# A graph network of four layers: layout and first projection in one stage, and other orders between the passes

## The chip, the cores and the metric

The kernel runs on one core of a Trainium2 chip. The metric is the time of one execution on the device in microseconds (us), median of several. A core has five engines with instruction streams of their own: PE (TensorE, matrix products and transpositions into PSUM), DVE (VectorE), ACT (ScalarE), POOL (GpSimd, which here issues the gathers) and SP (SyncE, which here issues plain DMAs). They meet only at semaphores, and at a barrier of all engines between two stages.

## The reference

6250 nodes with 256 features each pass four layers over the same 106250 edges, which are sorted by destination. Every layer ends in `x = layernorm(x + layer(x))`. The layers are a graph attention of 4 heads of 64 channels, a perceptron over summed neighbours, two attentions in a row, and a sum over relation-specific transforms.

```python
def layer0(x):                       # attention; layer 2 runs this twice, relu between
    x_lin = (x @ W).reshape(N, H, C)
    alpha = leaky_relu(a_src[src] + a_dst[dst])     # plus one loop per node
    ex = exp(alpha - segment_max(alpha, dst)[dst])
    alpha_n = ex / (segment_sum(ex, dst)[dst] + 1e-16)
    return segment_sum(x_lin[src] * alpha_n[:, :, None], dst).reshape(N, H * C) + bias
def layer1(h):
    z = (1.0 + eps) * h + segment_sum(h[src], dst)
    z = relu(z @ W1 + b1) @ W2 + b2
    return relu(layernorm(z + h) * gamma + beta)
def layer3(h):
    transformed = einsum('ni,rio->rno', h, weight)  # 16 relations
    return segment_sum(transformed[rel_type, src] * norm, dst)
```

## The kernel before, in words

The nodes form 49 blocks of 128, and these 7 groups of 7 (GROUP, GROUPS). The edges are walked in 879 tiles of up to 128 edges, each tile for one block of destinations, in 59 batches of up to 15 tiles. Two arrays stay in SBUF all the time: `g.X`, the nodes' features, 128 x 49 x 256, and `g.sums`, 128 x 49 x 268, which a pass sums into.

`graph_layers` runs a list of stages. Its order is: the layout of the walk (`lay_out_walk`, L104), the load of the nodes (`load_nodes`, L394), the first projection (`project`, L571); then five passes over the edges, with a stage behind each. A pass gathers, tile by tile, the rows of 128 sources from DRAM with POOL's indirect DMAs, and PE multiplies them by a matrix of ones and zeros that DVE makes, which adds them up by destination. Passes 1, 3 and 4 are attentions (`aggregate_attention`, L609: gather at L714, ACT's scalings at L815), passes 2 and 5 plain sums (`aggregate`, L1027). Behind the passes stand `finish_attention` (L1267, three times, each with other extras), `perceptron` (L1436, behind pass 2) and `last_norm` (L1618, behind pass 5).

The stages between the passes all go group by group, with loops that are counted on the engines:

- Layout: POOL gathers the tiles' edges as rows; DVE works out seven tables from them (L308 to L371), held in the space of `g.X`; PE turns each table in 7 tiles (L263), and ACT puts the turned tiles in place (L276). A second block makes two rows of gates. Only then is `g.X` free for the nodes.
- Projection (class at L429, used in three stages): SP copies a group of the input from SBUF to a buffer `y_in` (L476); per block PE transposes it in 2 pieces (L505), ACT copies the result (L523), PE multiplies (L513), ACT takes out 260 and 8 columns (L532, L535); SP stores a group of 938 KB to the table that the next pass gathers from. DVE prepares the weights first and splits the scores at the end.
- `finish_attention`: for a group DVE alone does the work, on 1792 columns at a time: the node's own row times its weight (L1413), plus the sum (L1416), times one over the denominator (L1417), plus the bias (L1418), added to `g.X` (L1426), and then a layer norm (`Norm`, L1120: statistics L1139, aggregation L1143, ACT's square root L1158, application L1152). The second one has a ReLU and the projection of the next attention in place of the norm; the third has the norm and `Transform` (L1162), the 16 relation matrices for every block: transposition L1222, 64 products per block L1239, ACT's 8 copies of 512 columns L1261, two stores.
- `perceptron`: DVE makes z (L1584), PE transposes it (L1495) and multiplies twice (L1505, L1515), ACT copies between (L1539, L1546, L1556), DVE does two layer norms and the terms between, and PE and ACT do the projection of the group before last.

A semaphore wait holds up everything behind it on the same engine, so that the order in which ACT's instructions are written decides what waits for what.

## Time and profile before

| | us |
|---|---|
| median of 3 runs (7237.25 to 7242.47) | 7241.6 |
| the profiled execution | 7239.65 |
| its span | 7237.7 |
| its mean granted TensorE clock, as a share of full speed | 0.759 |
| layout, load and first projection | 229.2 |
| five passes: 1146.5, 1112.5, 1135.5, 1135.7, 1112.6 | 5642.8 |
| first, second, third finishing stage | 146.1, 165.3, 725.8 |
| perceptron | 256.4 |
| last norm | 72.1 |

The stages are told apart in the trace by the barriers, and the table's lengths are the distances between them. Over the whole span PE is busy 63%, DVE 61%, ACT 43% and POOL 58%. These shares are means over stages of different kinds: POOL has no work outside the layout and the passes, and PE has none in the first and the last of the stages between.

### The profile page before, as it was taken

What the parts mean: (1) busy time and instruction counts of PE and PEld (TensorE: products, weight loads), DVE (VectorE), ACT (ScalarE), POOL (GpSimd) and SP (SyncE); (2) the same over time, 40 slices, a digit from 0 to 9 for tenths busy, and PEclk for the clock granted to TensorE, in tenths of its full rate; (3) what the DMA queues carried; (4) which work ended last, traced back from release to release, by engine and by line L of the source; (5) the groups of instructions that cost most, each with busy time, mean ns of one, the idle gap of its engine ahead of it and who ended that gap; (6) DMA issues with size and microseconds to landing.
All of it is one profiled execution on the core that took longest, in us unless ns stands there. A gap on an engine that the chain in (4) does not pass through costs nothing. (4 is left out here: it accounts for less than half of the span.)

```text
span 7237.7 us, 97535 instructions
## 1 busy us (share of the span) xinstructions
PE 4566.9 (63%) x17068; PEld 3313.9 (46%) x17068; DVE 4409.2 (61%) x15255; ACT 3078.1 (43%) x11915; POOL 4199.4 (58%) x4426
## 2 busy tenths in 40 slices
PE   3677777424444457677777467777779996454543
PEld 2444444213333346454454345444458885333332
DVE  2588788864444457778777667787851102554546
ACT  1577777400000014688787357777743331000000
POOL 0577777347777730777777067777720004777774
PEclk9777777667777778777777777777789998766666
DMA  3455555333333321444444344444445444333333
GB/s 109 149 165 160 165 160 165 113 93 105 105 105 105 105 66 72 136 139 136 138 139 137 111 130 139 136 139 138 136 132 171 169 164 126 105 104 105 105 105 93
DMA packets 446514, 918.24 MB, mean 127 GB/s; under 512 B 83768, under 2 KB 270405, under 8 KB 446181
## 3 DMA queue, kind: packets, MB, share of 16 engines
q0 software_dynamic: 211632, 594.38, 29.6%
q1 hardware_dynamic: 234565, 320.40, 13.4%
q8 instruction: 105, 1.72, 0.1%
q14 instruction: 212, 1.74, 0.1%
HBM read 721.94 MB, written 168.54 MB: 123 GB/s over the span
## 5 line engine op out<-in xcount | busy, mean ns | idle before, releaser
L714 POOL DMA_INDIRECT sb_a_rows<-gat_rows,sb_src_rows x2637 | 2517.1, 955 | 1457.9 <-issue 1258.2
L815 ACT ACTIVATE sb_a_rows<-sb_a_rows,sb_a_ex 128x65 f32<-128x65 f32 x10548 | 2546.9, 335 | 5.7
L785 PE MATMUL ps_a_psum<-sb_a_rows,sb_a_onehot 128*128 128x268 f32 x5274 | 2003.8, 528 | 392.1 <-DVE sb_a_onehot L827 215.6
L1073 PE MATMUL ps_a_psum<-sb_a_rows,sb_a_onehot 128*128 128x256 f32 x3516 | 1058.0, 469 | 1315.3 <-DMA sb_a_rows<-node_rows,sb_src_rows 738.8
L785 PEld LDWEIGHTS ps_a_psum<-sb_a_rows,sb_a_onehot 128*128 128x128 f32 x5274 | 1230.6, 255 | 922.1 <-DVE sb_a_onehot L827 643.1
L1073 PEld LDWEIGHTS ps_a_psum<-sb_a_rows,sb_a_onehot 128*128 128x128 f32 x3516 | 813.0, 241 | 1560.4 <-issue 1332.1
L1060 POOL DMA_INDIRECT sb_a_rows<-relation_rows,sb_rel_rows x879 | 833.5, 948 | 1024.6 <-ACTq L1050 757.1
L1104 DVE TENSOR_TENSOR sb_sums<-sb_sums,ps_a_psum 128x256 f32 x1758 | 735.3, 418 | 764.2 <-PE ps_a_psum L1073 745.8
L1060 POOL DMA_INDIRECT sb_a_rows<-node_rows,sb_src_rows x879 | 832.2, 947 | 447.3 <-issue 267.4
L846 DVE TENSOR_TENSOR sb_sums<-sb_sums,ps_a_psum 128x268 f32 x2460 | 1053.0, 428 | 36.4 <-PE ps_a_psum L785 22.5
L827 DVE TENSOR_SCALAR sb_a_onehot<-sb_iota_f,sb_place 128x128 f32<-128x128 f32 x2637 | 801.4, 304 | 37.1 <-issue 35.7
L1239 PE MATMUL ps_rel_py<-sb_rel_w,sb_rel_xt 128*128 128x256 f32 x3136 | 685.9, 379 | 0.0
L1239 PEld LDWEIGHTS ps_rel_py<-sb_rel_w,sb_rel_xt 128*128 128x128 f32 x3136 | 593.0, 190 | 78.8
L758 PE MATMUL ps_a_pnode<-sb_scores,sb_a_turned 128*128 x2655 | 351.3, 192 | 435.8 <-issue 382.8
L758 PEld LDWEIGHTS ps_a_pnode<-sb_scores,sb_a_turned 128*128 128x128 bf16 x2655 | 265.7, 101 | 594.6 <-issue 526.1
L1539 ACT ACTIVATE sb_mlp_zt<-ps_mlp_pt 128x256 f32<-128x256 f32 x49 | 18.1, 380 | 1153.1 <-PE ps_mlp_pt L1495 1152.8
L1158 ACT ACTIVATE sb_end_std<-sb_end_std 128x7 f32<-128x7 f32 x7 | 1.5, 208 | 1178.9 <-DVE sb_end_std L1145 1178.9
L1261 ACT ACTIVATE sb_rel_out<-ps_rel_py 128x512 f32<-128x512 f32 x392 | 234.1, 597 | 440.9 <-PE ps_rel_py L1239 440.9
L1088 DVE TENSOR_SCALAR sb_a_onehot<-sb_iota_f,sb_place,sb_edge_w 128x128 f32<-128x128 f32 x879 | 309.6, 353 | 175.6 <-issue 172.4
L810 ACT ACTIVATE sb_a_ex<-sb_a_alpha 128x124 f32<-128x124 f32 x177 | 54.2, 306 | 790.2 <-DVE sb_a_alpha L956 790.2
L1084 DVE TENSOR_SCALAR sb_a_onehot<-sb_iota_f,sb_place 128x128 f32<-128x128 f32 x879 | 268.0, 305 | 175.2 <-issue 172.2
L1413 DVE TENSOR_TENSOR sb_f_t<-sb_f_own_rows,sb_f_self_w 128x1792 f32<-128x1792 f32 x21 | 42.5, 2025 | 423.9 <-DMA sb_f_own_rows<-gat_rows 422.9
(192 smaller groups left out, 3392.0 us busy)
## 6 DMA issues: line engine op xcount, KB each, us to landing
relation_rows<-sb_rel_out SPq DMA_DIRECT2D x98, 1024.0 KB, 4.4
sb_a_turned<-edge_to_node SPq DMA_DIRECT2D x118, 480.0 KB
sb_a_rows<-gat_rows,sb_src_rows POOLq DMA_INDIRECT x2637
sb_a_places<-places_in_block SPq DMA_DIRECT2D x59, 480.0 KB
edge_to_node<-sb_a_turned SPq DMA_DIRECT2D x59, 480.0 KB
gat_rows<-sb_p_rows SPq DMA_DIRECT2D x21, 938.0 KB, 4.3
sb_f_own_rows<-gat_rows SPq DMA_DIRECT2D x21, 938.0 KB
sb_a_rows<-node_rows,sb_src_rows POOLq DMA_INDIRECT x879
```

What stands on the lines that cost most here:

```text
L714: pool.indirect_dma_start(out=G[:, q % SLOTS, k, :], out_offset=None, in_=g.table, in_offset=bass.IndirectOffsetOnAxis(ap=g.rows[:, q * K ...
L758: last = nc.tensor.matmul(p_node[:, k * 6 * HEADS:(k + 1) * 6 * HEADS], turned01[:, k * P:(k + 1) * P], g.scores[:, bass.ds(blk[k], 1), :, ...
L785: nc.tensor.matmul(p_sum[:, k % OHS, 0:ROW], onehot[:, k % OHS, :], G[:, b, k, :], start=True, stop=True).then_inc(summed, 1)
L815: last = act.activation(part, part, ACT.Copy, scale=ex[:, b, k * HEADS + h:k * HEADS + h + 1])
L827: dve.tensor_scalar(onehot[:, k % OHS, :], g.iota_f[:, :], g.place[:, bass.ds(s, 1)], None, ALU.is_equal)\
L846: dve.tensor_tensor(acc, acc, p_sum[:, k % OHS, 0:ROW], ALU.add)\
L1060: pool.indirect_dma_start(out=G[:, q % SLOTS, k, :], out_offset=None, in_=table, in_offset=bass.IndirectOffsetOnAxis(ap=rows[:, q * K + k: ...
L1073: nc.tensor.matmul(p_sum[:, k % OHS, 0:DIM], onehot[:, k % OHS, :], G[:, b, k, :], start=True, stop=True).then_inc(summed, 1)
L1084: dve.tensor_scalar(onehot[:, k % OHS, :], g.iota_f[:, :], g.place[:, bass.ds(s, 1)], None, ALU.is_equal)\
L1088: dve.tensor_scalar(onehot[:, k % OHS, :], g.iota_f[:, :], g.place[:, bass.ds(s, 1)], weights[:, bass.ds(s, 1)], ALU.is_equal, ALU.mult).t ...
L1104: dve.tensor_tensor(acc, acc, p_sum[:, k % OHS, 0:DIM], ALU.add)\
L1239: last = self.nc.tensor.matmul(self.p_y[:, n % self.BANKS, r * DIM:(r + 1) * DIM], self.xT[:, self.BUF[k], f * P:(f + 1) * P], self.w3[:, ...
```

## The change

All of it lies in the stages between the passes; `aggregate_attention` is as it was.

**The front.** Layout, load and first projection are one stage. The layout's scratch moves from `g.X` to `g.sums`, so that the nodes load into `g.X` early, in 8 DMAs on ACT's queue. PE and ACT follow one written order, `in_order`: 16 projected blocks, then each of the seven tables followed by one block, then each of the seven gates followed by two, then the rest. The first layer's bias is added to `g.X` by DVE in this stage.

```diff
+def lay_out_and_project(nc, sem, g, src, dst, etype, weight, x, W0, att_src, att_dst, bias):
...
+        room = flat(g.sums[:, :, :])
...
+        EARLY = 16
+        def in_order(table, gate, project):
+            n = 0
+            for n in range(EARLY):
+                project(n)
...
+            for a in range(NARR):
+                table(a)
+                project(EARLY + a)
+            for c in range(CHUNKS):
+                gate(c)
+                for k in range(2):
+                    project(EARLY + NARR + 2 * c + k)
+            for n in range(EARLY + NARR + 2 * CHUNKS, BLOCKS + 2):
+                project(n)
...
+                act.wait_ge(first_in, 16)
+                pr.load_weights(act)
+                for c in range(GROUPS):
+                    z = min((c + 1) * GROUP, BLOCKS - 1)
+                    act.dma_start(g.X[:, c * GROUP:z, :],
+                                  x[c * GROUP * P:z * P, :].rearrange("(b p) d -> p b d", p=P))\
+                        .then_inc(x_in[c], 16)
+                act.wait_ge(cleared, 1)
+                act.dma_start(g.X[0:LAST, BLOCKS - 1, :], x[(BLOCKS - 1) * P:NODES, :])\
+                    .then_inc(x_in[GROUPS - 1], 16)
+                act.wait_ge(pr.ready, 1)
+                in_order(table, gate, project)
...
+                for c in range(GROUPS):
+                    dve.wait_ge(pr.turned, (c + 1) * GROUP)
+                    dve.tensor_tensor(g.X[:, group_of(c), :], g.X[:, group_of(c), :],
+                                      bias_sb[:, :].unsqueeze(1).to_broadcast([P, GROUP, DIM]),
+                                      ALU.add).then_inc(biased, 1)
+                pr.split(dve)
```

**Shared pieces.** `Norm` falls into `spread` (DVE), `root` (ACT), `factors` (DVE) and `apply`, which is now ACT's; `Projection` transposes its input where it lies, without a copy, and can add a bias with a ReLU in ACT's copy; the own row's scaling can be ACT's; the plain pass takes the array to sum into: `g.sums` in pass 2, with only 256 of 268 columns cleared, and `g.X` itself in pass 5.

```diff
+    def apply(self, act, n, a, z, y):
+        act.wait_ge(self.coef_ok, n + 1)
+        for b in range(a, z):
+            last = act.activation(y(b), y(b), ACT.Identity, scale=self.inv[:, b:b + 1],
+                                  bias=self.shift[:, b:b + 1])
+        last.then_inc(self.applied, 1)
...
+    def turn(self, pe, n, y):
+        if n >= self.slots:
+            pe.wait_ge(self.copied, n - self.slots + 1)
+        for i in range(2):
+            last = self.nc.tensor.transpose(self.p_t[:, n % self.slots, i * P:(i + 1) * P],
+                                            y[:, i * P:(i + 1) * P], self.g.ident[:, :])
+        last.then_inc(self.turned, 1)
...
+        if bias is None:
+            act.activation(to, of, ACT.Copy).then_inc(self.copied, 1)
+            return
+        for i in range(2):
+            last = act.activation(to[:, i * P:(i + 1) * P], of[:, i * P:(i + 1) * P], ACT.Relu,
+                                  bias=bias[:, i:i + 1])
+        last.then_inc(self.copied, 1)
...
-                dve.memset(g.sums[:, :, :], 0.0)
...
+                if into is not g.X:
+                    dve.memset(into[:, :, 0:DIM], 0.0)
+                    dve.drain()
...
+                last = act.activation(self.T[:, c % 2, k, h * CH:(h + 1) * CH],
+                                      self.own_rows[:, c % 2, k, h * HC + 1:h * HC + 1 + CH],
+                                      ACT.Copy, scale=self.self_w[:, i:i + 1])
+        last.then_inc(self.scaled, 1)
```

**The three finishing stages** are three functions in place of one. All make the weights of all 49 blocks in one go. The first scales and applies the norm on ACT, with buffers for two groups. The second leaves the scaling on DVE. The third begins with a cut of 2 blocks and one of 5, and PE reads `g.X` directly.

```diff
+def finish_first(nc, sem, g, tag, guard):
...
+                act.wait_ge(at.weights_ok, 1)
+                for c in range(GROUPS + 2):
+                    if c < GROUPS:
+                        if c >= 2:
+                            act.wait_ge(summed, c - 1)
+                        at.scale_on_scalar(act, c)
+                    if c >= 2:
+                        ln.apply(act, c - 2, *cuts[c - 2], x)
+                    if 1 <= c <= GROUPS:
+                        ln.root(act, c - 1, *cuts[c - 1])
+            @block.vector
+            def _(dve):
+                w = Own(own)
+                at.weights(dve, w)
+                for c, (a, z) in enumerate(cuts):
+                    w.step(dve, at.average(dve, w, c))
+                    dve.tensor_tensor(g.X[:, a:z, :], g.X[:, a:z, :], at.value(c), ALU.add)\
+                        .then_inc(summed, 1)
+                    if c:
+                        ln.factors(dve, w, c - 1, *cuts[c - 1])
+                    dve.wait_ge(summed, c + 1)
+                    ln.spread(dve, w, a, z, x)
+                ln.factors(dve, w, GROUPS - 1, *cuts[GROUPS - 1])
...
+def finish_second(nc, sem, g, tag, guard, bias, next_bias, then):
...
+                for c, (a, z) in enumerate(cuts):
+                    if c >= 2:
+                        dve.wait_ge(pr.turned, (c - 1) * GROUP)
+                    at.scale_on_vector(dve, c)
+                    at.average(dve, w, c).then_inc(averaged, 1)
+                    if c == 0:
+                        pr.prepare(dve)
+                        dve.wait_ge(next_in, 16)
+                    dve.tensor_tensor(g.X[:, a:z, :], g.X[:, a:z, :],
+                                      next_sb[:, :].unsqueeze(1).to_broadcast([P, GROUP, DIM]),
+                                      ALU.add).then_inc(biased, 1)
+                pr.split(dve)
...
+def finish_third(nc, sem, g, tag, guard, rel):
...
+        cuts = [(0, 2), (2, GROUP)] + [(c * GROUP, (c + 1) * GROUP) for c in range(1, GROUPS)]
...
+                ln.root(act, 0, *cuts[0])
+                tr.copy_turned(act, 0)
+                for j in range(BLOCKS):
+                    if j in opens and opens[j] + 1 < len(cuts):
+                        n = opens[j] + 1
+                        ln.root(act, n, *cuts[n])
+                    if j + 1 < BLOCKS:
+                        tr.copy_turned(act, j + 1)
+                    tr.evacuate(act, j)
...
+                for n, (a, z) in enumerate(cuts):
+                    at.scale_on_vector(dve, n)
+                    w.step(dve, at.average(dve, w, n))
+                    dve.tensor_tensor(g.X[:, a:z, :], g.X[:, a:z, :], at.value(n), ALU.add)\
+                        .then_inc(summed, 1)
+                    dve.wait_ge(summed, n + 1)
+                    ln.spread(dve, w, a, z, x)
+                    ln.factors(dve, w, n, a, z)
+                    ln.apply_on_vector(dve, n, a, z, x, done)
```

**Perceptron and last norm.** z is written over the sums, `R` is held twice, and the loops are written out. ACT applies both norms, at the places that `norms` gives within the two layers of a later group.

```diff
+        Z = g.sums[:, :, 0:DIM]
...
+                    if c >= 2 and k == 2:
+                        ln1.root(act, c - 1, *span(c - 1))
+                    if c >= 2 and k == 4:
+                        ln2.apply(act, c - 2, *span(c - 2), x)
+                    if c >= 2 and k == 5:
+                        ln1.apply(act, c - 1, *span(c - 1), r)
+                    if c >= 2 and k == 8:
+                        ln2.root(act, c - 1, *span(c - 1))
...
+                for c in range(GROUPS - 2):
+                    layers(c + 2)
+                    project_group(c)
+                c = GROUPS - 1
+                ln1.root(act, c, *span(c))
+                ln2.apply(act, c - 1, *span(c - 1), x)
+                ln1.apply(act, c, *span(c), r)
+                project_group(c - 1)
+                ln2.root(act, c, *span(c))
+                ln2.apply(act, c, *span(c), x)
+                project_group(c)
...
+                    dve.tensor_tensor(rc, rc, with_b2[:, :, :], ALU.add).then_inc(added, 1)
+                    dve.wait_ge(added, c + 1)
+                    ln1.spread(dve, w, a, z, r)
+                    if c:
+                        ln2.factors(dve, w, c - 1, *span(c - 1))
+                    if c + 2 < GROUPS:
+                        make_z(c + 2)
+                    ln1.factors(dve, w, c, a, z)
+                    if c + 1 < GROUPS:
+                        with_bias(c + 1)
+                    dve.wait_ge(ln1.applied, c + 1)
+                    w.step(dve, dve.tensor_tensor(rc, rc, every(1), ALU.mult))
+                    w.step(dve, dve.tensor_tensor(rc, rc, every(2), ALU.add))
+                    dve.scalar_tensor_tensor(
+                        out=g.X[:, a:z, :], in0=rc, scalar=0.0, in1=g.X[:, a:z, :], op0=ALU.max,
+                        op1=ALU.add).then_inc(used, 1)
+                    dve.wait_ge(used, c + 1)
+                    ln2.spread(dve, w, a, z, x)
+                ln2.factors(dve, w, GROUPS - 1, *span(GROUPS - 1))
...
+                for c in range(GROUPS + 1):
+                    if c < GROUPS:
+                        ln.root(act, c, *cuts[c])
+                    if c:
+                        ln.apply(act, c - 1, *cuts[c - 1], x)
...
+                for c in range(GROUPS + 1):
+                    if c < GROUPS:
+                        ln.spread(dve, w, *cuts[c], x)
+                    if c:
+                        ln.factors(dve, w, c - 1, *cuts[c - 1])
```

The next rows are ACT's order in the front, before: every table in its turn, with nothing between (L276 is the copy of a turned tile).

```order
L276 ACT_TABLE_LOAD
L276 ACTIVATE sb_src_rows<-ps_w_p_tr 128x128 x6
L276 ACTIVATE sb_src_rows<-ps_w_p_tr 128x117
L276 ACTIVATE sb_rel_rows<-ps_w_p_tr 128x128 x6
L276 ACTIVATE sb_rel_rows<-ps_w_p_tr 128x117
L276 ACTIVATE sb_place<-ps_w_p_tr 128x128 x6
```

Now, at the 16th block and behind it (L341 is the copy of a turned tile; L608, L621 and L624 are the three of the projection):

```order
L608 ACTIVATE sb_p_yt<-ps_p_pt 128x256
L621 ACTIVATE sb_p_rows<-ps_p_py 128x4x65
L624 ACTIVATE sb_p_v<-ps_p_py 128x4x2
L341 ACTIVATE sb_src_rows<-ps_w_p_tr 128x128 x6
L341 ACTIVATE sb_src_rows<-ps_w_p_tr 128x117
L608 ACTIVATE sb_p_yt<-ps_p_pt 128x256
L621 ACTIVATE sb_p_rows<-ps_p_py 128x4x65
L624 ACTIVATE sb_p_v<-ps_p_py 128x4x2
L341 ACTIVATE sb_rel_rows<-ps_w_p_tr 128x128 x6
```

A block of the projection now stands between two tables on ACT, as it does on PE.

ACT's order in the perceptron, before, at steps 4 to 8 of a group's layers (`sb_mlp_zt`, `sb_mlp_ht` and `sb_mlp_out` are the three copies of a block, `sb_mlp_norm_std` the root):

```order
L1539 ACTIVATE sb_mlp_zt<-ps_mlp_pt 128x256
L1546 ACTIVATE sb_mlp_ht<-ps_mlp_ph,sb_mlp_b 128x128 x2
L1556 ACTIVATE sb_mlp_out<-ps_mlp_pz 128x256
L1546 ACTIVATE sb_mlp_ht<-ps_mlp_ph,sb_mlp_b 128x128 x2
L1556 ACTIVATE sb_mlp_out<-ps_mlp_pz 128x256 x2
L1157 REGISTER_ALU
L1158 ACTIVATE sb_mlp_norm_std<-sb_mlp_norm_std 128x7
```

Now, at the same place (`sb_mlp_r` takes the part of `sb_mlp_out`; L525 is the application of a norm, L511 the root):

```order
L1640 ACTIVATE sb_mlp_r<-ps_mlp_pz 128x256
L525 ACTIVATE sb_x<-sb_x,sb_mlp_n_shift,sb_mlp_n_inv 128x256 x7
L1623 ACTIVATE sb_mlp_zt<-ps_mlp_pt 128x256
L1631 ACTIVATE sb_mlp_ht<-ps_mlp_ph,sb_mlp_b 128x128 x2
L1640 ACTIVATE sb_mlp_r<-ps_mlp_pz 128x256
L525 ACTIVATE sb_mlp_r<-sb_mlp_r,sb_mlp_n_shift,sb_mlp_n_inv 128x256 x7
L1623 ACTIVATE sb_mlp_zt<-ps_mlp_pt 128x256
L1631 ACTIVATE sb_mlp_ht<-ps_mlp_ph,sb_mlp_b 128x128 x2
L1640 ACTIVATE sb_mlp_r<-ps_mlp_pz 128x256
L1631 ACTIVATE sb_mlp_ht<-ps_mlp_ph,sb_mlp_b 128x128 x2
L1640 ACTIVATE sb_mlp_r<-ps_mlp_pz 128x256 x2
L511 ACTIVATE sb_mlp_n_std<-sb_mlp_n_std 128x7
```

Two runs of 7 activations of 256 columns now stand among the copies that PE waits for.

DVE's order in the first finishing stage, before, a whole group (rows of registers and the other six of L1139 are left out):

```order
L1413 TENSOR_TENSOR sb_f_t<-sb_f_own_rows,sb_f_self_w 128x1792
...
L1416 TENSOR_TENSOR sb_f_t<-sb_f_t,sb_sums 128x1792
...
L1417 TENSOR_TENSOR sb_f_t<-sb_f_t,sb_f_den 128x1792
...
L1418 TENSOR_TENSOR sb_f_t<-sb_f_t,sb_f_bias 128x1792
...
L1426 TENSOR_TENSOR sb_x<-sb_x,sb_f_t 128x1792
...
L1139 BN_STATS sb_f_stats<-sb_x 128x6
...
L1143 BN_AGGR sb_f_mv<-sb_f_stats 128x2 x7
...
L1145 TENSOR_SCALAR sb_f_std<-sb_f_mv 128x7
...
L1148 RECIPROCAL sb_f_inv<-sb_f_std 128x7
...
L1149 SCALAR_TENSOR_TENSOR sb_f_shift<-sb_f_mv,sb_f_inv 128x7
...
L1152 TENSOR_SCALAR sb_x<-sb_x,sb_f_inv,sb_f_shift 128x256 x7
```

Now a group reads:

```order
L1240 TENSOR_TENSOR sb_f_t<-sb_f_t,sb_sums 128x1792
L1241 TENSOR_TENSOR sb_f_t<-sb_f_t,sb_f_den 128x1792
L1291 TENSOR_TENSOR sb_x<-sb_x,sb_f_t 128x1792
L516 RECIPROCAL sb_f_inv<-sb_f_std 128x7
L517 SCALAR_TENSOR_TENSOR sb_f_shift<-sb_f_mv,sb_f_inv 128x7
L501 BN_STATS sb_f_stats<-sb_x 128x6 x7
L504 BN_AGGR sb_f_mv<-sb_f_stats 128x2 x7
L506 TENSOR_SCALAR sb_f_std<-sb_f_mv 128x7
```

The first scaling, the bias and the application have left DVE, and the factors of a group stand within the next one.

## Rows read from the trace of the kernel before

**Rows 1.** Busy time by stage: stretch in us, length, engines (instructions), PEclk, DMA share, GB/s.

```profile
0.00:107.00 107.00, 38.07 (x113) 22.88 (x113) 33.97 (x86) 13.62 (x50) 16.57 (x31) 1.00 0.27 53
...
107.00:129.80 22.80, 0.00 (x0) 0.00 (x0) 0.27 (x1) 0.00 (x0) 0.00 (x0) 1.00 0.87 281
...
129.80:229.20 99.40, 65.44 (x294) 50.95 (x294) 6.95 (x17) 36.49 (x147) 0.00 (x0) 0.94 0.38 138
...
229.20:1375.70 1146.50, 817.02 (x2879) 532.06 (x2879) 925.53 (x3532) 867.08 (x3575) 843.34 (x879) 0.74 0.55 158
...
1375.70:1521.80 146.10, 0.00 (x0) 0.00 (x0) 120.76 (x245) 10.44 (x14) 0.00 (x0) 0.50 0.29 91
...
2634.30:2890.70 256.40, 177.52 (x980) 149.92 (x980) 173.25 (x394) 103.30 (x358) 0.00 (x0) 0.85 0.16 57
...
4026.20:4191.50 165.30, 71.56 (x294) 54.71 (x294) 86.20 (x94) 37.39 (x147) 0.00 (x0) 0.73 0.39 124
...
5327.20:6053.00 725.80, 689.67 (x3234) 605.34 (x3234) 120.79 (x245) 249.85 (x449) 0.00 (x0) 0.98 0.49 166
...
7165.60:7237.70 72.10, 0.00 (x0) 0.00 (x0) 55.10 (x176) 1.45 (x7) 0.00 (x0) 0.50 0.27 89
```

**Rows 2.** Timeline of POOL in the first pass: start, duration, instruction, count, idle before.

```profile
231.23 0.95 POOL L714 DMA_INDIRECT sb_a_rows<-gat_rows,sb_src_rows  x1 [0.30 <-issue]
```

**Rows 3.** Timeline of DVE and PE in layout and first projection.

```profile
43.67 1.56 DVE L308 CAST sb_x<-sb_w_rowi 128x2695 f32<-128x2695 int32 x1 [19.35 <-DMA sb_w_roww<-weight_table,sb_w_tid]
...
63.55 18.12 PE L263 MATMUL ps_w_p_tr<-sb_ident,sb_x 128*128 128x128 f32 x43
...
97.99 1.26 DVE L371 CAST sb_gates<-sb_w_along 128x885 bf16<-128x885 f32 x1 [0.76 <-issue]
...
145.16 1.06 PE L513 MATMUL ps_p_py<-sb_p_wx,sb_p_yt 128*128 128x264 f32 x4
...
146.27 1.06 PE L513 MATMUL ps_p_py<-sb_p_wx,sb_p_yt 128*128 128x264 f32 x4
...
168.78 1.97 PE L513 MATMUL ps_p_py<-sb_p_wx,sb_p_yt 128*128 128x264 f32 x4
```

**Rows 4.** Timeline of DVE in the first group of the first finishing stage.

```profile
1383.55 2.02 DVE L1413 TENSOR_TENSOR sb_f_t<-sb_f_own_rows,sb_f_self_w 128x1792 f32<-128x1792 f32 x1 [1.39 <-DMA sb_f_own_rows<-gat_rows]
...
1389.84 2.02 DVE L1418 TENSOR_TENSOR sb_f_t<-sb_f_t,sb_f_bias 128x1792 f32<-128x1792 f32 x1
...
1394.20 2.39 DVE L1139 BATCH_NORM_STATS2 sb_f_stats<-sb_x 128x6 f32 x7 [0.15 <-DVE sb_x L1426]
...
1396.73 0.58 DVE L1143 BATCH_NORM_AGGREGATE sb_f_mv<-sb_f_stats 128x2 f32<-128x6 f32 x7 [0.15 <-DVE sb_f_stats L1139]
...
1398.23 2.35 DVE L1152 TENSOR_SCALAR sb_x<-sb_x,sb_f_inv,sb_f_shift  x7
```

**Rows 5.** ACT's scalings: timeline, last batch of the first pass; whole span by line.

```profile
1364.39 8.73 ACT L815 ACTIVATE sb_a_rows<-sb_a_rows,sb_a_ex 128x65 f32<-128x65 f32 x36
...
L815 ACT ACTIVATE sb_a_rows<-sb_a_rows,sb_a_ex 128x65 f32<-128x65 f32 x10548 | 2546.9, 335 | 5.7
```

**Rows 6.** ACT by line in the first projection: total us, mean ns, idle before.

```profile
L523 ACT ACTIVATE sb_p_yt<-ps_p_pt 128x256 f32<-128x256 f32 x49 | 18.5, 391 | 58.8 <-PE ps_p_pt L505 58.6
L535 ACT ACTIVATE sb_p_v<-ps_p_py 128x8 f32 x49 | 9.0, 183 | 0.0
```

**Rows 7.** Timeline of PE: first transposition of the perceptron's third and fourth group.

```profile
2700.91 1.11 PE L1495 MATMUL ps_mlp_pt<-sb_ident,sb_mlp_z 128*128 128x128 f32 x4 [14.22 <-DVE sb_mlp_z L1584]
...
2731.39 0.65 PE L1495 MATMUL ps_mlp_pt<-sb_ident,sb_mlp_z 128*128 128x128 f32 x4
```

**Rows 8.** Timeline of PE: the first relation transposition.

```profile
5356.47 0.66 PE L1222 MATMUL ps_rel_pt<-sb_ident,sb_rel_x_in 128*128 128x128 f32 x2 [31.11 <-DMA sb_rel_x_in<-sb_x]
```

**Rows 9.** Loads of the relations' weights, line L1196.

```profile
DMA to landing us min/median/max: 11.9/14.6/17.3
```

**Rows 10.** Part 6 of the page: stores of a group's projected rows, KB, us to landing.

```profile
gat_rows<-sb_p_rows SPq DMA_DIRECT2D x21, 938.0 KB, 4.3
```

1135 lines of the change are left out of this document (540 added, 595 removed).

## The prediction

> **What bounds the kernel now.** I read first the table by stage [rows 1]. It falls into two kinds. The five passes take 1112.5 to 1146.5 us each, 5642.8 together (the first of them is in the rows), and in each POOL issues 879 gathers; one is busy 0.95 and follows the last after 0.30 [rows 2], and 879 x 1.25 = 1099. So POOL's cadence sets a pass, though DVE is busy 926 of 1147 us in the first. The other stages, 1595 us, are each bound by something else, and the change is in them alone. In the first finishing stage DVE is busy 120.8 of 146.1 and PE never; in the last norm DVE 55.1 of 72.1; in the perceptron nothing is full (PE 177.5, DVE 173.3, ACT 103.3 of 256.4), so a chain through several engines sets it; in the second finishing stage DVE's 86.2 and PE's 71.6 stand one behind the other in 165.3; in the third PE is busy 689.7 of 725.8; in the front, layout, load and projection are 107.0 + 22.8 + 99.4 = 229.2 in series, with PE idle through the load. Next I read unit times in the timelines [rows 3 to 7], then what PE waited for as the third stage begins [rows 8, 9].
>
> **Unit times.** A DVE operation on 1792 columns is 2.02, with the issue 2.05; seven statistics 2.39, seven aggregations 0.58, seven applications 2.35 [rows 4]. ACT: 8 columns 0.183, 256 columns 0.391 [rows 6], so 0.84 ns a column on 0.176; 36 scalings of 65 columns run in 8.73, 0.243 apart [rows 5]. A block of the projection is 1.11 from start to start, 146.27 - 145.16, while the same four products once take 1.97 in place of 1.06 [rows 3].
>
> The norm's application on ACT (256 columns, two pointers) isn't in the trace. Below: 0.29 apart, the copy's 0.391 less an overlap of 0.1, so 2.0 for seven. Above: no overlap, 0.60 each, 4.2. One pointer costs about 0.1 by the scalings (0.335 each by the line's mean [rows 5], against 0.176 + 0.055), so I take 0.50 apart and **3.5 for seven**; on DVE they cost 2.35.
>
> The Trainium skill, page ScalarE: Activation LUTs, section Rules for kernel authors, says to put multiply and add on VectorE and not on ScalarE. By rows it holds here per operation, 3.5 against 2.35. Its section What ACT_TABLE_LOAD costs prices such an activation at 186 ns + 0.833 a column + 93 a pointer, less 93 in a row: 3.4 to 3.5 for seven, the same sum.
>
> **Front, 229.2 to 134.** Removed: the wait for the layout before the nodes load, 22.8 of load, and the copies to `y_in`. The edge rows still arrive at 43.7 and are cast by 45.2 [rows 3]. PE can begin blocks at about 31, an estimate from the 22.8 us of load beside the gathers, and does 16 by 31 + 16 x 1.11 = 49. Then seven times a table, 7 x 0.42 (18.12 / 43 [rows 3]) + a block, 4.05: to 77. Seven gates with two blocks, about 3.0 each: to 98. DVE's casts behind the gates are 8.1 as before (97.99 to 106.1 [rows 3]), then seven bias additions 14.4, the split of the scores 3, barrier 1: 125. The last 12 blocks, 13.3, and their store, 4.3 [rows 10] with 1.5 around it, end at 118 beside that. If PE runs at 1.97/1.06 of these times, 16 blocks end at 64, tables at 99, gates at 120, and the stage at 147. The projection before had both block times though its mean granted clock was 0.94, and now PE waits between blocks for ACT. I take 134: **-95**, ends -104 and -82.
>
> **First finishing stage, 146.1 to 94.** DVE loses the first scaling, the bias and the application, and does 3 x 2.05 + 2.39 + 0.58 + 0.9 of small ones = 10.1 a group. ACT now has 28 scalings of 0.243 = 6.8, 3.5 and the root 0.2 = 10.5: ACT is the bound. Rows land at 7.8 (first operation at 1383.55 [rows 4], stage start 1375.7); two scalings 13.6; five groups x 10.5 = 52.5; DVE's tail 10.8; last application 3.5; store and barrier 5.5: 93.6. **-52**, ends -57 and -45. That ACT waits for its norm behind the next scaling costs nothing more, since both are in the 10.5.
>
> **Perceptron, 256.4 to 266.** The later groups' cycle before is 2731.39 - 2700.91 = 30.5 [rows 7]. Now ACT does, inside the layers of a group that PE feeds it, first the seven of the second norm of two groups back, then the seven of the first norm of one group back; the copies behind them on ACT wait, PE waits for those, and DVE waits for the first norm. Cycle: the layers' steps up to there 10.4 (five of nine steps in the 30.5 less the projection, an estimate), the applications 7.0, less 1.0 of overlap, 16.4; then DVE's multiply, add and maximum 3 x 2.05, statistics 3.2 and 0.2 = 9.6, during which the layers end; the root 0.2; the projection 9.7 (7 x 1.11 and a start of 2). Sum 35.9, 5.4 more. Against that the stage starts some 6 earlier (z needs only epsilon, not all the weights), and its first groups overlap better: the first projection ends at 85 of the stage against 97. Then 4 x 35.9 = 144 gives 229, and the tail, 7.2 of roots and applications, 10.1, 0.6, 3.5, 10.1, store 5.8 and waits 1, gives 266. **+10**. Ends: 2.0 a burst takes 3 off six cycles, -10; a slower clock of PE in the new gaps (granted mean 0.85 before [rows 1]) adds 15, +25. What speaks against the loss: two applications, 4.7 a group, leave DVE.
>
> **Second finishing stage, 165.3 to 84.** Gone: ReLU on DVE with its write-back and copy to `y_in`, and denominators group by group. DVE has 4 x 2.06 = 8.25 a group, 57.8; first rows at 6.5, an estimate a little under the 7.8 above, as they are asked for first; preparing the weights 4.3 (with the split of the scores it is DVE's 6.95 of the projection stage [rows 1]); less the last bias addition, which lies beside the projection, -2: 66.6. Last group's projection 7.8 + 1.5, store and barrier 5.5 and launch 2.5: 84. ACT's ReLU in two pieces, 0.60 in place of 0.39, lies under DVE's 8.25. **-81**, ends -88 and -70 (PE at 1.97 a block is 13.8 a group, above 8.25, if it lasts).
>
> **Third, 725.8 to 718.** PE's products stay, 49 x 14.0. First transposition at 5356.47 [rows 8], 29.3 into the stage; a first cut of two blocks could let it begin at 17, when the weights land (17.3 at most [rows 9]). But on ACT the root of the second cut stands ahead of the first block's copies out of PSUM, and comes at about 29, so that PE fills four banks and waits 5.5. **-8**, ends -13 and +2.
>
> **Last norm, 72.1 to 40.** DVE falls from 9.2 (2.05 + 2.39 + 0.58 + 2.35 and small ones, waits among them) to 3.9 a group: 1 + 27.5 + 3.5 + store and barrier 8 = 40. ACT's 3.7 a group is below. **-32**, ends -36 and -27.
>
> **Passes: 0.** Their gathers and table are the same. The clear of the sums that pass 5 loses lies beside its first gathers. Ends -5 and +10.
>
> **Sum.** -95 - 52 + 10 - 81 - 8 - 32 = -258. Span 7237.7 - 258 = 6979.7; the execution lies 1.95 over its span, and the median 1.95 over that execution: 6983.6, **6984**.
>
> **Rivals.**
> *ACT's new work is hidden* (0.17): bursts cost the low end. Perceptron -20, front at its warm end -9, finishing stage at DVE's 10.1 -3, last norm -2: 6950. For it: ACT is busy only 103 of 256 in the perceptron. Against: both bursts stand in a chain, not in ACT's slack.
> *PE's clock falls in the woven front and the gaps* (0.20): front +13, perceptron +15, second stage +3: about 7015. For it: blocks of 1.97 at 168.78; against: 0.94 granted in the same stretch. The Trainium skill, page TensorE: Matmul & The Clock Gate, section A second HAM failure mode: psum-queue depth-cycling, has a kernel whose short idles between groups made the clock swing and cost throughput; by it this rival would be the likeliest, and the trace agrees in part, in that both block times occur.
> *Slower than before* (0.01): the gathers' cadence. There are 4395; from 258 / 4395 = 0.059 us more each, that is from 1.31 us on in place of 1.25, it eats the gain, and at 1.32 the kernel takes about 7290. Nothing speaks for it but that tables are now written from other places of SBUF; the cadence is the same in all five passes.
> *The change doesn't do what it says* has no place: the order of the instructions shows it.
>
> **How the numbers follow.** Forecast 0.62. Its own range, from ends that are independent, is 6955 to 7010; to hold 8 in 10 with the two rivals, 6945 to 7025. A measurement tells 0.2%, 14.5 us, from no change. Faster needs more than 14.5 of the 258: the sum of every upper end, -82 - 45 + 25 - 70 + 2 - 27 + 10 = -187, still is. Faster 0.985, same 0.005, slower 0.01.
>
> **What would show it.** Passes within 1112 to 1147. In the front, 16 blocks before 50 and a stage of 125 to 147, with DVE's bias additions last. In the first finishing stage ACT all but full, 10.5 a group. In the perceptron 35.9 between later groups, PE waiting for ACT's copies behind L525. In the second stage DVE full at 8.25. In the third a wait of 5 on four full banks. I am wrong if an application is far from 0.50 on ACT, if PE's blocks stay at 1.97, or if the perceptron's cycle is below 30.

## The result, and the profile after

The changed kernel takes **6994.5 us** (median of four runs, 6990.8 to 6996.8), before 7242.0 in the same session: a ratio of 0.9659, 95% interval 0.9642 to 0.9676. The forecast was 6984, range 6945 to 7025. Its profiled execution has a span of 6990.8, 246.9 under the 7237.7 of before.

The busy time by stage of the kernel after, in the columns of [rows 1]: front, first pass, first finishing stage, perceptron, second and third finishing stage, last norm.

```profile
0.00:122.90 122.90, 84.33 (x407) 65.01 (x407) 52.21 (x116) 49.15 (x197) 16.54 (x31) 0.97 0.60 159
...
122.90:1270.40 1147.50, 826.39 (x2879) 541.90 (x2879) 922.99 (x3532) 867.00 (x3575) 846.04 (x879) 0.73 0.55 158
...
1270.40:1389.60 119.20, 0.00 (x0) 0.00 (x0) 68.94 (x146) 73.71 (x253) 0.00 (x0) 0.51 0.35 110
...
2500.90:2772.50 271.60, 186.97 (x980) 155.55 (x980) 139.06 (x303) 147.27 (x456) 0.00 (x0) 0.84 0.10 31
...
3906.00:3989.60 83.60, 59.32 (x294) 47.84 (x294) 66.05 (x56) 48.24 (x196) 0.00 (x0) 0.86 0.54 169
...
5124.40:5838.90 714.50, 690.57 (x3234) 605.87 (x3234) 102.32 (x210) 249.41 (x450) 0.00 (x0) 0.99 0.48 160
...
6951.50:6990.80 39.30, 0.00 (x0) 0.00 (x0) 23.35 (x119) 25.09 (x56) 0.00 (x0) 0.52 0.49 163
```

The first column after the stretch is its length. The engines' sums hardly moved: DVE lost 149 of 4409, ACT gained 140. What moved is the length of stages in which no engine was full.

| stage | before | after | change | forecast |
|---|---|---|---|---|
| front | 229.2 | 122.9 | -106.3 | -95 |
| first finishing stage | 146.1 | 119.2 | -26.9 | -52 |
| perceptron | 256.4 | 271.6 | +15.2 | +10 |
| second finishing stage | 165.3 | 83.6 | -81.7 | -81 |
| third finishing stage | 725.8 | 714.5 | -11.3 | -8 |
| last norm | 72.1 | 39.3 | -32.8 | -32 |
| five passes | 5642.8 | 5639.7 | -3.1 | 0 |
| sum | 7237.7 | 6990.8 | -246.9 | -258 |

The passes are as they were, stage by stage within 2.1 us, and POOL is busy 4199.5, before 4199.4.

**First finishing stage**, the one place that is far off. ACT's timeline in it: application to group 0, scaling of group 3, scaling of group 4.

```profile
1298.93 3.53 ACT L525 ACTIVATE sb_x<-sb_x,sb_f_shift,sb_f_inv 128x256 f32<-128x256 f32 x7
...
1310.18 2.02 ACT L1229 ACTIVATE sb_f_t<-sb_f_own_rows,sb_f_self_w 128x64 f32<-128x64 f32 x8 [7.61 <-DMA sb_f_own_rows<-gat_rows]
...
1327.97 2.26 ACT L1229 ACTIVATE sb_f_t<-sb_f_own_rows,sb_f_self_w 128x64 f32<-128x64 f32 x9 [7.46 <-DMA sb_f_own_rows<-gat_rows]
```

Seven applications take 3.53, 28 scalings 6.79, as forecast. But from the fourth group on ACT waits 7.5 us for own rows ahead of every scaling: the period is 1327.97 - 1310.18 = 17.8, not 10.5. ACT is busy 73.7 of 119.2.

**Second finishing stage.** The same kind of wait stands here, on DVE, ahead of the scaling of the fourth group:

```profile
3942.16 2.02 DVE L1219 TENSOR_TENSOR sb_f_t<-sb_f_own_rows,sb_f_self_w 128x1792 f32<-128x1792 f32 x1 [2.17 <-DMA sb_f_own_rows<-gat_rows]
```

The groups behind it wait 0.70, 0.39 and 0.17, some 3.4 us together. SP asks for each of these groups only behind a store of projected rows.

**Perceptron.** A cycle of the kernel after, on ACT (second norm applied, first norm applied, second root), on DVE (the multiply behind the first norm), and on PE (the first product of the projection, now, a cycle and three cycles later; the last two lines are the same product before the change, four cycles apart):

```profile
2634.40 3.54 ACT L525 ACTIVATE sb_x<-sb_x,sb_mlp_n_shift,sb_mlp_n_inv 128x256 f32<-128x256 f32 x7
...
2638.86 3.55 ACT L525 ACTIVATE sb_mlp_r<-sb_mlp_r,sb_mlp_n_shift,sb_mlp_n_inv 128x256 f32<-128x256 f32 x7
...
2651.86 0.21 ACT L511 ACTIVATE sb_mlp_n_std<-sb_mlp_n_std 128x7 f32<-128x7 f32 x1 [5.70 <-DVE sb_mlp_n_std L506]
...
2642.45 2.02 DVE L1721 TENSOR_TENSOR sb_mlp_r<-sb_mlp_r,sb_mlp_vec 128x1792 f32<-128x1792 f32 x1 [9.37 <-ACT sb_mlp_r L525]
...
2615.64 2.12 PE L596 MATMUL ps_p_py<-sb_p_wx,sb_p_yt 128*128 128x264 f32 x4 [6.22 <-ACT sb_p_yt L608]
...
2652.39 2.13 PE L596 MATMUL ps_p_py<-sb_p_wx,sb_p_yt 128*128 128x264 f32 x4 [6.22 <-ACT sb_p_yt L608]
...
2724.36 2.13 PE L596 MATMUL ps_p_py<-sb_p_wx,sb_p_yt 128*128 128x264 f32 x4 [6.22 <-ACT sb_p_yt L608]
...
2722.13 2.13 PE L513 MATMUL ps_p_py<-sb_p_wx,sb_p_yt 128*128 128x264 f32 x4 [4.51 <-ACT sb_p_yt L523]
...
2840.12 2.13 PE L513 MATMUL ps_p_py<-sb_p_wx,sb_p_yt 128*128 128x264 f32 x4 [4.51 <-ACT sb_p_yt L523]
```

This cycle is 2652.39 - 2615.64 = 36.75, the longest of four; the mean of three is (2724.36 - 2615.64) / 3 = 36.2. Before it was (2840.12 - 2722.13) / 4 = 29.5, the 30.5 of [rows 7] being one of the longer ones. Both bursts stand in a row on ACT (3.54 and 3.55); DVE waits 9.37 for the second of them, then ACT waits 5.70 for DVE, and PE 6.22 for ACT. After such a wait four products take 2.13 where they otherwise take 1.06, as they did before the change behind waits of 4.51.

**Front.** DVE's cast of the edge rows, PE's first products of the projection, the first table, the first gate, and DVE's bias additions:

```profile
48.79 1.56 DVE L400 CAST sb_sums<-sb_w_rowi 128x2695 f32<-128x2695 int32 x1 [20.53 <-DMA sb_sums<-weight_table,sb_w_tid]
...
35.84 2.10 PE L596 MATMUL ps_p_py<-sb_p_wx,sb_p_yt 128*128 128x264 f32 x4 [10.55 <-ACT sb_p_yt L608]
...
53.86 0.38 PE L284 MATMUL ps_w_p_tr<-sb_ident,sb_sums 128*128 128x128 f32 x2
...
78.75 0.61 PE L295 MATMUL ps_w_p_tr<-sb_w_diags,sb_w_ones 128*128 128x128 f32 x4
...
104.44 13.65 DVE L475 TENSOR_TENSOR sb_x<-sb_x,sb_p_bias 128x1792 f32<-128x1792 f32 x7
```

The edge rows come 5.1 us later than before ([rows 3]: 43.67) and PE's first product at 35.8. From there PE runs without a wait above 1 us: seven tables with a block each in 78.75 - 53.86 = 24.9, seven gates with two blocks at 2.67 each, and 1.06 for every block's products but those of the first three. The first table follows the last of the 16 blocks without a wait, so the rows were there in time: in this execution PE's late start sets the front, and not the cast. Where the rows come later still, they do: in the profile of experiment 5, whose front is the same, they were cast at 52.3, PE waited 1.83 for the first table, and the front took 125.2.

### The profile page after: what moved, and what is told of

It is laid out like the page before. It is cut to its first block and busy times, and to the rows that moved or that the text cites. A ratio compares the mean times of both kernels' runs of the same rounds, so it can differ in the third digit from the quotient of the medians.

```text
span 6990.8 us, 94344 instructions
## 1 busy us (share of the span) xinstructions
PE 4591.8 (66%) x17068; PEld 3341.3 (48%) x17068; DVE 4260.2 (61%) x14944; ACT 3218.2 (46%) x12351; POOL 4199.5 (60%) x4426
## 3 DMA queue, kind: packets, MB, share of 16 engines
q1 hardware_dynamic: 216361, 287.66, 12.5%
## 5 line engine op out<-in xcount | busy, mean ns | idle before, releaser
L1124 PE MATMUL ps_a_psum<-sb_a_rows,sb_a_onehot 128*128 128x256 f32 x3516 | 1087.1, 480 | 1259.9 <-DMA sb_a_rows<-node_rows,sb_src_rows 684.1
L836 PEld LDWEIGHTS ps_a_psum<-sb_a_rows,sb_a_onehot 128*128 128x128 f32 x5274 | 1242.8, 257 | 924.9 <-DVE sb_a_onehot L878 644.5
L1124 PEld LDWEIGHTS ps_a_psum<-sb_a_rows,sb_a_onehot 128*128 128x128 f32 x3516 | 838.2, 247 | 1508.8 <-issue 1203.7
L1155 DVE TENSOR_TENSOR sb_sums<-sb_sums,ps_a_psum 128x256 f32 x879 | 369.9, 421 | 391.9 <-PE ps_a_psum L1124 380.2
L1139 DVE TENSOR_SCALAR sb_a_onehot<-sb_iota_f,sb_place,sb_edge_w 128x128 f32<-128x128 f32 x879 | 314.8, 358 | 437.1 <-issue 232.8
L1155 DVE TENSOR_TENSOR sb_x<-sb_x,ps_a_psum 128x256 f32 x879 | 368.5, 419 | 315.5 <-PE ps_a_psum L1124 299.7
L511 ACT ACTIVATE sb_end_std<-sb_end_std 128x7 f32<-128x7 f32 x7 | 1.4, 197 | 1125.6 <-DVE sb_end_std L506 1125.6
```

The costliest lines, as they stand in the source:

```text
L836: nc.tensor.matmul(p_sum[:, k % OHS, 0:ROW], onehot[:, k % OHS, :], G[:, b, k, :], start=True, stop=True).then_inc(summed, 1)
L1124: nc.tensor.matmul(p_sum[:, k % OHS, 0:DIM], onehot[:, k % OHS, :], G[:, b, k, :], start=True, stop=True).then_inc(summed, 1)
L1139: dve.tensor_scalar(onehot[:, k % OHS, :], g.iota_f[:, :], g.place[:, bass.ds(s, 1)], weights[:, bass.ds(s, 1)], ALU.is_equal, ALU.mult).t ...
L1155: dve.tensor_tensor(acc, acc, p_sum[:, k % OHS, 0:DIM], ALU.add)\
```

## The experiments

Every edit is to the changed kernel unless another is named. Since barriers stand between the stages, one profile gives all stage lengths; where an edit is worth less than the 2 to 3 us by which runs differ, the stage in the trace decides. A stage's edges are read to about 0.6 us. In all runs the stages that were not edited stayed within 1.6 us, and each pass within 2.6, of the lengths above; the front alone varies more by itself, 121.8 to 125.2.

### 1. Rows asked for early in the first finishing stage

Theory: SP's queue sets this stage. SP asks for the rows of group c+2, then waits for group c's norm to store it. The rows of group c+3 are thus asked for only when group c is finished, though their buffer has long been free. The rival: the DMA is just slow there.

```diff
             def _(sp):
-                at.load(sp, 0)
-                at.load(sp, 1)
+                for c in range(4):
+                    at.load(sp, c)
                 for c, (a, z) in enumerate(cuts):
-                    if c + 2 < GROUPS:
-                        at.load(sp, c + 2)
+                    if c + 4 < GROUPS:
+                        at.load(sp, c + 4)
                     sp.wait_ge(ln.applied, c + 1)
```

> Edit to the changed kernel: in the first finishing stage SP asks for four groups of own rows before its first wait for a store, and for group c+4 ahead of store c. Theory A (the order on SP's queue sets the stage: rows of group c+3 are asked for only behind the store of group c, so that application, load and scaling stand in series, 17.8 us a group): the wait of 7.5 us ahead of each L1229 from the fourth group on goes, ACT is full at 10.5 a group, and the stage falls from 119.2 to about 94, the kernel by 25 to about 6969. Theory B (ACT itself is slower than its unit times, or the 7.5 us are the DMA's own time under load): the stage stays at 115 to 119 and the kernel within 0.1%.

Measured: 6964.9 us (6962.1 to 6967.2), 29.6 less. ACT's timeline in that stage (application, scaling, next application) and its stretch:

```profile
1300.02 3.53 ACT L525 ACTIVATE sb_x<-sb_x,sb_f_shift,sb_f_inv 128x256 f32<-128x256 f32 x7
...
1303.56 6.78 ACT L1229 ACTIVATE sb_f_t<-sb_f_own_rows,sb_f_self_w 128x64 f32<-128x64 f32 x28
...
1310.25 3.53 ACT L525 ACTIVATE sb_x<-sb_x,sb_f_shift,sb_f_inv 128x256 f32<-128x256 f32 x7
...
1271.70:1360.20 88.50, 0.00 (x0) 0.00 (x0) 68.63 (x146) 73.28 (x253) 0.00 (x0) 0.50 0.47 149
```

The waits are gone, the period is 1310.25 - 1300.02 = 10.2, and the stage takes **88.5**: the order on SP's queue cost 30.7. Theory A holds; the forecast of 94 had counted on loads in time, which only this kernel has.

### 2. The order of the bursts in the perceptron

```diff
                         ln1.root(act, c - 1, *span(c - 1))
-                    if c >= 2 and k == 4:
+                    if c >= 2 and k == 3:
+                        ln1.apply(act, c - 1, *span(c - 1), r)
+                    if c >= 2 and k == 8:
                         ln2.apply(act, c - 2, *span(c - 2), x)
-                    if c >= 2 and k == 5:
-                        ln1.apply(act, c - 1, *span(c - 1), r)
                     if c >= 2 and k == 8:
```

> Edit to the changed kernel: on ACT in the perceptron the seven applications of the first norm go from step 5 to step 3 of the layers, those of the second norm from step 4 to step 8, ahead of the second root; no work is added or taken. Theory A (the chain first norm applied, DVE's 9.6 us, second root sets the cycle, and both bursts stand in it): the first norm is applied some 6 us earlier in the cycle, the cycle falls from 36.8 to 33 to 35, the stage from 271.6 to 254 to 263, the kernel by 9 to 18. Theory B (the cycle is set by the sum of ACT's and PE's work, whose clock falls in the gaps, wherever the bursts stand): the stage stays within 5 us of 271.6.

Measured: 6976.4 us (6969.2 to 6978.2), 18 less; the stage is **252.1** and its cycles 31.9 to 33.1. With the same work, only moved, 19.5 us of the stage are gone, a little more than the upper end of what theory A gave (254). What costs is the place of the bursts in the chain. The stage is now shorter than the 256.4 of before.

### 3. The norms applied by DVE in the perceptron

```diff
                         ln1.root(act, 0, *span(0))
-                    if c == 1 and k == 5:
-                        ln1.apply(act, 0, *span(0), r)
                     if c == 1 and k == 8:
...
                         ln1.root(act, c - 1, *span(c - 1))
-                    if c >= 2 and k == 4:
-                        ln2.apply(act, c - 2, *span(c - 2), x)
-                    if c >= 2 and k == 5:
-                        ln1.apply(act, c - 1, *span(c - 1), r)
                     if c >= 2 and k == 8:
...
                 ln1.root(act, c, *span(c))
-                ln2.apply(act, c - 1, *span(c - 1), x)
-                ln1.apply(act, c, *span(c), r)
                 project_group(c - 1)
                 ln2.root(act, c, *span(c))
-                ln2.apply(act, c, *span(c), x)
                 project_group(c)
...
                         ln2.factors(dve, w, c - 1, *span(c - 1))
+                        ln2.apply_on_vector(dve, c - 1, *span(c - 1), x, ln2.applied)
                     if c + 2 < GROUPS:
...
                     ln1.factors(dve, w, c, a, z)
+                    ln1.apply_on_vector(dve, c, a, z, r, ln1.applied)
                     if c + 1 < GROUPS:
...
                 ln2.factors(dve, w, GROUPS - 1, *span(GROUPS - 1))
+                ln2.apply_on_vector(dve, GROUPS - 1, *span(GROUPS - 1), x, ln2.applied)
                 pr.split(dve)
```

> Edit to the changed kernel: both norms of the perceptron are applied by DVE (seven in 2.35 us each time) in place of ACT (3.54); ACT keeps the roots at their places. Theory A (ACT's bursts stall PE and DVE, DVE has 17 us idle a cycle): the cycle falls from 36.8 to about 30.5, the stage to about 240, the kernel by about 32, though DVE's busy time there rises by 33. Theory B (DVE's in-order chain is as bad a place): the cycle stays at 35 or more and the stage at 262 or more.

Measured: 6953.6 us (6952.3 to 6955.4), 41 less, where theory A had 32. ACT's second root, DVE's reciprocal behind the first root, and the stage's stretch:

```profile
2604.36 0.21 ACT L511 ACTIVATE sb_mlp_n_std<-sb_mlp_n_std 128x7 f32<-128x7 f32 x1 [3.59 <-DVE sb_mlp_n_std L506]
...
2619.84 0.20 DVE L516 RECIPROCAL sb_mlp_n_inv<-sb_mlp_n_std 128x7 f32<-128x7 f32 x1 [5.67 <-ACT sb_mlp_n_std L511]
...
2502.90:2734.70 231.80, 173.01 (x980) 148.04 (x980) 171.36 (x401) 101.91 (x358) 0.00 (x0) 0.87 0.12 36
```

The stage is **231.7**, though DVE is busy 171.4 in it in place of 139.1: 32 us more of work on DVE make it 40 us shorter. What is left is in the same rows: DVE waits 5.67 for the first root, which ACT takes two steps into the next layers, and ACT waits 3.59 for the second.

### 4. The front without weaving

```diff
-            n = 0
-            for n in range(EARLY):
-                project(n)
             for a in range(NARR):
                 table(a)
-                project(EARLY + a)
             for c in range(CHUNKS):
                 gate(c)
-                for k in range(2):
-                    project(EARLY + NARR + 2 * c + k)
-            for n in range(EARLY + NARR + 2 * CHUNKS, BLOCKS + 2):
+            for n in range(BLOCKS + 2):
                 project(n)
```

> Edit to the changed kernel: PE and ACT do all seven tables, then all seven gates, then all 49 blocks of the projection, without weaving; the rest of the one stage is the same. Theory A (the projection's 35 us ahead of the tables are what weaving brings): PE begins its blocks at about 78 instead of 24, ends them at about 135, and the stage takes about 142 in place of 122.9, the kernel 19 more. Theory B (DVE's tables, casts and bias additions set the end, the order of PE's work does not): DVE's casts come earlier, the stage stays below 128.

Measured: 7016.7 us (7014.8 to 7019.2), 22 more; the front is **149.0**, 26 longer. It is 7 over the expectation, and the trace shows where: ACT's wait, PE's product that ends the wait on ACT, and the busy times of the stretch around it and of the one behind it.

```profile
110.99 0.39 ACT L615 ACTIVATE sb_p_rows<-ps_p_py 128x260 f32<-128x260 f32 x1 [4.96 <-DMA gat_rows<-sb_p_rows]
...
111.59 2.10 PE L590 MATMUL ps_p_py<-sb_p_wx,sb_p_yt 128*128 128x264 f32 x4 [3.89 <-ACT sb_p_v L618]
...
108.00:112.00 4.00, 0.41 (x1) 0.44 (x2) 0.00 (x0) 1.01 (x6) 0.00 (x0) 0.79 1.08 324
...
112.00:116.00 4.00, 4.00 (x12) 2.96 (x12) 0.00 (x0) 1.24 (x7) 0.00 (x0) 0.50 0.04 12
```

ACT waited 4.96 us for a store of projected rows, whose buffer it needed (the DMA share is 1.08 around it), and PE 3.9 for ACT. Behind that the granted clock (the column after POOL) stood at 0.50 of full speed, the 1.2 GHz level, and the product took 2.10 in place of 1.06. Theory A holds: the woven order is worth 26 us of the front, of which this wait and its slow products are some 6 or 7. SP issues the stores of the layout's marks just then, from 90.7 to 99.3, right behind the first store of projected rows (90.2); in the woven order they come 10 us behind that store (57.1 against 46.8). That this causes the wait was not tried.

### 5. DVE in place of ACT in the other norms

The edit is to the kernel of experiment 1.

```diff
                         at.scale_on_scalar(act, c)
-                    if c >= 2:
-                        ln.apply(act, c - 2, *cuts[c - 2], x)
                     if 1 <= c <= GROUPS:
...
                         ln.factors(dve, w, c - 1, *cuts[c - 1])
+                        ln.apply_on_vector(dve, c - 1, *cuts[c - 1], x, ln.applied)
                     dve.wait_ge(summed, c + 1)
...
                 ln.factors(dve, w, GROUPS - 1, *cuts[GROUPS - 1])
+                ln.apply_on_vector(dve, GROUPS - 1, *cuts[GROUPS - 1], x, ln.applied)
...
                         ln.root(act, c, *cuts[c])
-                    if c:
-                        ln.apply(act, c - 1, *cuts[c - 1], x)
...
                         ln.factors(dve, w, c - 1, *cuts[c - 1])
+                        ln.apply_on_vector(dve, c - 1, *cuts[c - 1], x, ln.applied)
```

> Edit to the kernel with early loads in the first finishing stage: there and in the last norm DVE applies the norm (2.35 us for seven) in place of ACT (3.54). Theory A (ACT's application pays where DVE bounds the stage and nothing is behind the burst on ACT): the first finishing stage goes from 88.5 to about 105 (DVE 10.1 + 2.35 = 12.5 a group), the last norm from 38.7 to about 53 (3.9 + 2.35 = 6.25 a group), the kernel from 6965 to about 6995. Theory B (VectorE is the better engine for it everywhere, as in the perceptron): both stages stay or get shorter.

Measured: 6984.7 us (6983.0 to 6986.4), 20 more than experiment 1. The first finishing stage is **100.9** (period 11.85 in place of 10.2) and the last norm **48.1** (5.8 a group in place of 3.5 on ACT). The same exchange that gains 40 us in the perceptron costs 12 and 9 here, so theory A holds; both costs are under the numbers given, since DVE's side was taken too full (11.85 for 12.5, 5.8 for 6.25).

### 6. Bias additions in DVE's wait

Three of the seven additions go ahead of the gates.

```diff
+                def add_bias(c):
+                    dve.wait_ge(pr.turned, (c + 1) * GROUP)
+                    dve.tensor_tensor(g.X[:, group_of(c), :], g.X[:, group_of(c), :],
+                                      bias_sb[:, :].unsqueeze(1).to_broadcast([P, GROUP, DIM]),
+                                      ALU.add).then_inc(biased, 1)
                 dve.wait_ge(const, 10)
                 diagonals(0)
+                dve.wait_ge(bias_in, 16)
+                for c in range(3):
+                    add_bias(c)
                 for c in range(CHUNKS):
...
-                dve.wait_ge(bias_in, 16)
-                for c in range(GROUPS):
...
+                for c in range(3, GROUPS):
+                    add_bias(c)
                 pr.split(dve)
```

> Edit to the changed kernel: in the front DVE adds the bias to the first three groups of g.X in the 15.9 us in which it waits for the first gate, not behind the casts. Theory A (DVE's last run of additions and the split end the stage): DVE's run of 13.65 shortens by 5.9, and the stage goes from 122.9 to about 119, where the last projected group's store (PE ends at 112.7, then about 6) takes over. Theory B (the store ends it already): the stage stays within 1 us. In both the kernel moves by less than 5 us, so the stage in the trace decides.

Measured: 6991.7 us (6990.4 to 6995.2), the front **124.6** in the profile, where theory A had 119. By its length alone this says nothing, for in this profile the edge rows were cast only at 53.9, 5.1 later than in the changed kernel. PE's wait for the first table, and its last products, here and in the changed kernel:

```profile
56.64 0.44 PE L284 MATMUL ps_w_p_tr<-sb_ident,sb_sums 128*128 128x128 f32 x2 [2.63 <-DVE sb_sums L406]
...
115.48 2.84 PE L601 MATMUL ps_p_py<-sb_p_wx,sb_p_yt 128*128 128x264 f32 x12
...
109.85 2.84 PE L596 MATMUL ps_p_py<-sb_p_wx,sb_p_yt 128*128 128x264 f32 x12
```

Here the rows came so late that PE waited for them, and the granted clock from 56.6 to 66.6 was 0.52. That is what lengthened this front. Its end tells what the edit does: from PE's last product to the end of the stage it is 124.6 - 118.3 = 6.3, and in the changed kernel 122.9 - 112.7 = 10.2. These 3.9 us less are what theory A gave (122.9 - 119). The other profiles agree: about 10.1 in every woven kernel without this edit (experiments 1 to 3, 5 and 7 to 9), 6.2 in experiments 10 to 12, which have it. Theory A holds for the end of the stage.

### 7. The first root inside the projection

The edit is to the kernel of experiment 3.

```diff
                         ln2.root(act, 0, *span(0))
-                    if c >= 2 and k == 2:
+                    if c == 2 and k == 2:
                         ln1.root(act, c - 1, *span(c - 1))
...
                             pr.evacuate(act, c * GROUP + k - 1)
+                        if k == 5 and c + 2 < GROUPS:
+                            ln1.root(act, c + 2, *span(c + 2))
...
                 c = GROUPS - 1
-                ln1.root(act, c, *span(c))
                 project_group(c - 1)
```

> Edit to the kernel whose perceptron norms are applied by DVE: ACT takes the first norm's root inside the projection of the group before, at its fifth block, and not at step 2 of the next layers. Theory A (DVE's 5.7 us of waiting for that root and PE's 4.1 for the second root behind it are one chain): both waits go, the cycle falls from 29.5 to 24.5 to 26, near DVE's 24.3 and PE's 25 of work, the stage from 231.7 to 208 to 217, the kernel from 6954 to about 6935. Theory B (another order only moves the wait): the cycle stays above 28.

Measured: 6928.9 us (6923.7 to 6931.0), 25 less than experiment 3. PE's first product of the projection in two cycles, and the stage:

```profile
2621.59 1.16 PE L596 MATMUL ps_p_py<-sb_p_wx,sb_p_yt 128*128 128x264 f32 x4 [1.40 <-ACT sb_p_yt L608]
...
2645.36 1.16 PE L596 MATMUL ps_p_py<-sb_p_wx,sb_p_yt 128*128 128x264 f32 x4 [1.05 <-ACT sb_p_yt L608]
...
2500.00:2707.50 207.50, 164.47 (x980) 141.36 (x980) 171.09 (x401) 101.41 (x358) 0.00 (x0) 0.90 0.12 40
```

The cycle is 2645.36 - 2621.59 = 23.8, the stage **207.6**. Within the later cycles the waits of 4.1 us of experiment 3 are gone, and so are the slow products: 1.16 in place of 2.13, granted clock 0.90 in place of 0.87 (0.84 in the changed kernel). PE's busy time is 164.5, in experiment 3 173.0 and in the changed kernel 187.0, with no product less. Theory A holds.

### 8. A root inside the copies of the third stage

PE had one short wait in the kernel after, at the second block:

```profile
5151.55 4.80 PE L1417 MATMUL ps_rel_py<-sb_rel_w,sb_rel_xt 128*128 128x256 f32 x21 [2.16 <-ACT sb_rel_out L1432]
```

```diff
-    def evacuate(self, act, j):
+    def evacuate(self, act, j, inside=None):
         for n in range(self.FULL):
+            if n == 5 and inside:
+                inside()
             if n % (self.FULL // 2) == 0 and j:
...
                 for j in range(BLOCKS):
-                    if j in opens and opens[j] + 1 < len(cuts):
-                        n = opens[j] + 1
+                    n = opens.get(j, -2) + 1
+                    if j and 0 <= n < len(cuts):
                         ln.root(act, n, *cuts[n])
...
                         tr.copy_turned(act, j + 1)
-                    tr.evacuate(act, j)
+                    tr.evacuate(act, j, None if j else lambda: ln.root(act, 1, *cuts[1]))
```

> Edit to the changed kernel: in the third finishing stage ACT takes the root of the second cut between the fifth and sixth copy of the first block's products, not ahead of all of them. Theory A (PE's wait of 2.2 us at 5151.5 is for PSUM banks that ACT holds behind that root): the wait goes, and the stage is about 712 in place of 714.5. Theory B (the wait was bound to come, for the second cut's norm, one block later): the stage stays within 0.5 us of 714.5. The kernel moves by less than can be timed; the stage in the trace decides.

Measured: 6993.9 us (6988.6 to 6997.9), the stage **712.0**; the wait is gone. Theory A. Of the 5.5 us that the prediction had PE lose here, 2.2 had been lost.

### 9. Four groups of nodes loaded late

The front's start, in the kernel after: SP's write of the weights to the table, POOL's first gather of edge rows, ACT's issue of seven loads.

```profile
14.59 5.04 SPq L241 DMA_DIRECT2D weight_table<-edge_weight  x1
...
29.77 1.10 POOL L220 DMA_INDIRECT sb_w_rowi<-edge_table,sb_w_tid  x1 [25.83 <-DMA weight_table<-sb_w_fill_f]
...
7.74 24.11 ACTq L357 DMA_DIRECT2D sb_x<-x  x7
```

ACT spends 24.11 us on issuing seven loads, and its first copy comes at 35.3. The edit takes four of them out of the start.

```diff
+                def load_x(c):
+                    z = min((c + 1) * GROUP, BLOCKS - 1)
+                    act.dma_start(g.X[:, c * GROUP:z, :],
+                                  x[c * GROUP * P:z * P, :].rearrange("(b p) d -> p b d", p=P))\
+                        .then_inc(x_in[c], 16)
                 def project(n):
+                    if n in (9, 11, 13, 15):
+                        load_x((n - 9) // 2 + 3)
                     if n < BLOCKS:
...
                 pr.load_weights(act)
-                for c in range(GROUPS):
...
+                for c in range(3):
+                    load_x(c)
                 act.wait_ge(cleared, 1)
```

> Edit to the changed kernel: in the front ACT issues only the first three groups' loads of g.X (and the short last block's) ahead of everything, and the other four between its copies of blocks 9 to 15. Theory A (the 7.7 to 33.9 us that ACT spends issuing eight loads hold up its first copy at 35.3, and the 6.4 MB beside the gathers of the edge rows make these arrive at 48.8 in place of 43.7): the first copy comes at about 30, the rows at 44 to 46, and the front takes 117 to 120 in place of 122.9. Theory B (the rows wait for something else, and the later loads then collide with the first stores of projected rows): rows within 1 us of 48.8, the front at 122 or more.

Measured: 6994.6 us (6993.3 to 6996.6), no change; the front is **126.0**. Half of theory A fell. First and last gather of the edge rows, and their cast:

```profile
29.41 1.10 POOL L220 DMA_INDIRECT sb_w_rowi<-edge_table,sb_w_tid  x1 [25.47 <-DMA weight_table<-sb_w_fill_f]
...
45.82 0.94 POOL L222 DMA_INDIRECT sb_sums<-weight_table,sb_w_tid  x1 [0.30 <-issue]
...
51.25 1.56 DVE L405 CAST sb_sums<-sb_w_rowi 128x2695 f32<-128x2695 int32 x1 [22.37 <-DMA sb_sums<-weight_table,sb_w_tid]
```

ACT was free early (it loaded its function table at 25.1, in the changed kernel at 34.0), and PE's first product came at 29.5 in place of 35.8. But the gathers began at 29.4, as in the changed kernel, and the rows came 5.4 us behind the last gather, where it had been 2.6; the late loads, issued from 39 on, would explain that. PE had done its 16 blocks and waited:

```profile
53.99 0.69 PE L284 MATMUL ps_w_p_tr<-sb_ident,sb_sums 128*128 128x128 f32 x2 [6.91 <-DVE sb_sums L411]
```

Behind this wait the granted clock was 0.50 from 54 to 62, so that the front is longer though its first table began no later than before (53.99 against 53.86). And the start of the gathers doesn't hang on the four loads that were moved. Left beside the writing of the tables, at 10 to 22 us, are the first three and the short one.

### 10 to 12. All together, and the loads behind the tables

Experiment 10 is the changed kernel with the edits of 1, 3, 6, 7, 8 and 9. Experiment 12 is the same without 9.

> The changed kernel with six edits together: early loads in the first finishing stage, norms of the perceptron on DVE with the first root inside the projection, the second cut's root inside the first block's copies in the third stage, three bias additions in DVE's wait in the front, and four groups of g.X loaded late. If the stages are independent (they lie between barriers), the lengths read so far add up: -30.7 - 63.6 - 2.3 and -4 to -8 in the front, 6994.5 - 103 = about 6891 (6885 to 6897). If one disturbs another (the clock of PE, the queues), the sum is missed by more than 6.

> The kernel with six edits without the one that loads four groups of g.X late: all eight loads at the start, as in the changed kernel. With theory A of the run before it (the tables' writing collides with the first loads in both) the front is within 2 us of the 120.6 with late loads, and the kernel within 5 us of 6896. With late loads a gain of their own, the front is 123 or more.

Measured: **6895.7** (6893.1 to 6897.7) and 6892.0 (6890.2 to 6897.9), fronts of 120.6 and 119.7. The stages add up as read apart (88.4, 210.0, 82.9, 712.7, 38.7), though the front gained 2.3 of the 4 to 8 that were expected, and loading four groups late is worth nothing in this form.

Experiment 11 changes experiment 10: the loads begin when the tables are written, and the other four groups come later.

```diff
                 def project(n):
-                    if n in (9, 11, 13, 15):
-                        load_x((n - 9) // 2 + 3)
+                    if n in (13, 16, 18, 20):
+                        load_x((13, 16, 18, 20).index(n) + 3)
                     if n < BLOCKS:
...
                 pr.load_weights(act)
+                act.wait_ge(tabbed, 16 * 17)
                 for c in range(3):
```

> Edit to the kernel with six edits: ACT waits for the edge tables to be written before it issues the first three groups' loads of g.X, and issues the other four at blocks 13 to 20, behind the last gather of the edge rows. Theory A (with g.X loaded from the start, SP's writes of the edge tables collide with it: its issues take until 22.9 where they took until 17.2, POOL's gathers begin at 28.6 to 30.7 in place of 24.5, and the front's chain shifts by that): gathers begin at 24.5 to 25.5, the rows are cast from 44 to 46, the front takes 115 to 118 in place of 120.6. Theory B (the gathers' start isn't bound to that traffic): gathers from 28 on, front 120 or more.

Measured: **6888.5 us** (6887.5 to 6890.1), 7.3 less than experiment 10 and 3.5 less than 12: 0.9513 of before, interval 0.9500 to 0.9526, and 106 us below the changed kernel. First and last gather, the cast, PE's first product and first table, and the front's stretch; then the first gather before the change; then PE's first product and first table in experiment 12:

```profile
24.77 1.10 POOL L220 DMA_INDIRECT sb_w_rowi<-edge_table,sb_w_tid  x1 [20.82 <-DMA weight_table<-sb_w_fill_f]
...
41.26 0.94 POOL L222 DMA_INDIRECT sb_sums<-weight_table,sb_w_tid  x1 [0.30 <-issue]
...
43.70 1.56 DVE L406 CAST sb_sums<-sb_w_rowi 128x2695 f32<-128x2695 int32 x1 [15.61 <-DMA sb_sums<-weight_table,sb_w_tid]
...
31.98 2.10 PE L607 MATMUL ps_p_py<-sb_p_wx,sb_p_yt 128*128 128x264 f32 x4 [1.05 <-ACT sb_p_yt L619]
...
50.18 0.38 PE L284 MATMUL ps_w_p_tr<-sb_ident,sb_sums 128*128 128x128 f32 x2
...
0.00:115.20 115.20, 84.52 (x407) 65.21 (x407) 52.27 (x116) 49.18 (x197) 16.65 (x31) 0.99 0.66 169
...
24.54 1.10 POOL L184 DMA_INDIRECT sb_w_rowi<-edge_table,sb_w_tid  x1 [20.58 <-DVE sb_w_tid L304]
...
36.69 2.10 PE L601 MATMUL ps_p_py<-sb_p_wx,sb_p_yt 128*128 128x264 f32 x4 [11.58 <-ACT sb_p_yt L613]
...
54.66 0.38 PE L284 MATMUL ps_w_p_tr<-sb_ident,sb_sums 128*128 128x128 f32 x2
```

The gathers begin at 24.8, as before the change, the rows are cast at 43.7 ([rows 3]: 43.67), and the front takes **115.2**. So the 5.1 us by which the rows came late in the changed kernel come from loading the nodes beside the writing of the tables.

But early rows are not what shortens this front. In the profiles of the changed kernel and of experiment 12 the first table follows the 16 blocks without a wait, so the rows had come in time. In experiments 5, 6, 9 and 10, where PE did wait for the rows, the first table began 2.74 behind the cast; by that, an estimate, rows cast at 47.7, as in experiment 12, would have let the tables begin at 50.4, and here they begin at 50.2. The 4.5 us of the front are those by which PE starts earlier, at 31.98 in place of 36.69: ACT issues its first loads in 4.6 us (23.9 to 28.5) and the others between later copies. Experiment 10 had an early start too (29.0), but its late loads were issued while the gathers ran, the rows were cast at 51.3, and PE waited 8.05 for them. Experiment 11 moved both the first loads and the late ones, and the two were not tried apart.

## Why the prediction was right, and where a step of it was not

The time lay 10.5 us above the forecast, inside the likeliest case's own range, and came about by the mechanism that it gave: nothing in the passes, ACT's and DVE's work rearranged between them, and the perceptron slower. Two terms were off by more than 10, in opposite directions, and the sum is better than its parts: that it came so near is in part luck.

- **Front, -95 forecast, -106.3 measured.** "If PE runs at 1.97/1.06 of these times" did not come about: the granted clock is 0.97 over the stage, all blocks but the first three take 1.06, and the stage lies at the warm end (122.9, forecast 125). Inside it steps missed and made up for each other. PE's start was late (31 forecast, 35.8 measured, behind ACT's issuing of loads), so that the 16 blocks ended at 54 and not before 50. "The edge rows still arrive at 43.7" was wrong too (48.8, by experiment 11 because of the nodes' loads beside the tables' writing), but cost nothing in this execution. Against that, tables with a block took 3.56 each (forecast 4.05) and gates with two blocks 2.67 (3.0): the block's 1.11 was as forecast, seven transpositions took some 2.45 in place of 2.94, and a gate 0.45 in place of 0.8.
- **First finishing stage, -52 forecast, -26.9 measured: the step that failed.** The prediction has "five groups x 10.5 = 52.5" with ACT as the bound. It counted what ACT and DVE do and took the rows as there. Left out was the order on SP's queue, in which each load stands behind the store of a finished group. Experiment 1 puts it at 30.7 us. The unit prices were right (3.5 for seven applications, 6.8 for 28 scalings), and with the loads early the stage takes 88.5, 5 under the 94.
- **Perceptron, +10 forecast, +15.2 measured.** The cycle of 35.9 was 36.2 on the mean, and the chain was the one given; experiments 2 and 3 confirm it, by moving the bursts and by taking them off ACT. The difference lies ahead of the cycles and behind them: the first projection ends at 88.5 of the stage (forecast 85), the four cycles to the end of the fifth take 144.1 (144), and the tail 39.0 (37, though the terms given for it add up to 38.3). Why the start came 3.5 late was not tried.
- **Second finishing stage, -81 and -81.7.** The term met the measurement, and no run took its parts apart, so that its mechanism is only consistent with the trace: DVE is busy 66.1 of 83.6. In part it is luck: DVE's four operations took 8.0 a group in place of 8.25, and DVE waited 3.4 us for own rows, for which the sum had no term, as it had none in the first finishing stage.
- **Third stage, -8 and -11.3.** PE began at 5133.9, 9.5 into the stage, and its products when the weights had landed, at 5140.6. The wait behind the second cut's root was 2.2 and not 5.5 (experiment 8).
- **Last norm, -32 and -32.8.** The prediction had DVE as the bound, at 3.9 a group, and "ACT's 3.7 a group is below". DVE took 3.4 a group, and ACT's applications at 3.53, ending 6.97 for the last two groups in a row, set the end. The two are so near each other that the term came out right with the wrong engine. Experiment 5 shows what DVE alone would cost.
- **The rivals.** That ACT's new work is hidden was excluded by the perceptron, 15.2 longer with a cycle of 36.2. Low clocks in the woven front didn't occur in the changed kernel (0.97), but did in experiments 6 and 9, where PE waited for the rows (0.52 and 0.50 for 8 to 10 us). In the perceptron they occurred for some 4 us of a cycle behind the long waits, but hardly more than before the change (mean granted clock 0.84, before 0.85). The gathers' cadence stayed (POOL busy 4199.5 of 4199.4).
- The Trainium skill, page ScalarE: Activation LUTs, section What ACT_TABLE_LOAD costs, gives, as an estimate worked out from its figures, 0.585 us for an activation of 256 columns with two pointer operands; the trace has 0.586 in the first finishing stage. The rule of the Trainium skill, same page, section Rules for kernel authors, multiply and add on VectorE, held per operation (seven in 2.35 against 3.54) and for the perceptron (experiment 3), and did not hold for the first finishing stage and the last norm, where following it cost 12 and 9 us (experiment 5).

## What to carry to other kernels

An operation's price on another engine says little about where to put it: seven applications of a norm, 1.2 us dearer on ACT, gained where DVE was full and nothing stood behind them on ACT, and cost 40 us where they stood in a chain that PE and DVE waited for. Look at what stands behind the moved work on its new queue, and at the DMA queues too: a load written behind a wait for a store is bound to that store, however free its buffer is. When a bulk load is moved beside an early chain, look at two things: how long its issuing holds the engine that the chain needs, and which small transfers of the chain it delays. Then ask which of the two ends last, for only that one is in the time: in the profile of the changed front it was the issuing, and the rows' 5 us of lateness cost nothing.

## What the runs showed of the hardware

- Issuing a DMA can hold an engine for long: ACT needed 24.1 us to issue seven loads of up to 896 KB in a row while the DMA share was 1.01 to 1.09 (10 to 30 us). In experiment 9 three of them took 0.37 to 0.39 each, between 39 and 44 us, and a fourth, at 46, took 2.96.
- The granted clock fell to 0.50, the 1.2 GHz level, behind waits of PE: 3.9 us in experiment 4, 6.2 in the perceptron of the kernel after (products of 2.13 in place of 1.06), 4.1 in experiment 3, 6.9 in experiment 9; also behind 1.83 in experiment 5's front (products of 1.97). Behind the waits of 1.1 and 1.4 us in experiment 7 the products took 1.16 at a granted clock of 1.00. The length of the last wait alone doesn't tell which: behind 2.45 us in the kernel after's perceptron (at 2606) the granted clock stayed at 1.00.
